# Pair rows of a recommendation tower: gathered whole and moved to the quadrants by copies on the SP queue

## The edit

The rows of a unit are gathered whole by one indirect DMA into a landing place, and 16 copies on the SP queue take the quarters of its four blocks of 32 items to the quadrants of the buffer that `turn` reads. The turns come in the order of `TURNS`, by half of the batch, at new places in VectorE's order, and the copies stand between the weight loads at `SHUFFLE_AT`. Up to turn 11 there are two landing places, then one. Some operand halves move by a few steps.

```diff
+TURNS = tuple((2 * side + e, 2 * half + u) for side in range(2) for half in range(2) for e in range(2) for u in range(2)
+              ) + tuple((e, u) for e in (4, 5) for u in range(BT))
+TURN_SLOTS = (5, 6, 7, 8, 9, 10, 11, 12, 19, 20, 21, 22, 23, 25, 27, 29, 44, 45, 46, 48, 50, 52, 54, 56)
+ROWS_RING = 2
+TWO_PLACES = 12
+def raw_place(n):
+    return n % 2 if n < TWO_PLACES else 0
+def load_after(slot):
+    return next(n for n in range(RAW, len(LOADS)) if FREED[n - RAW][2] > slot)
+SHUFFLE_AT = tuple(load_after(TURN_SLOTS[n - ROWS_RING] + 2 if n >= ROWS_RING else 2 * n + 4) for n in range(len(TURNS)))
...
         def _(sp):
+            def to_quadrants(n):
+                sp.wait_ge(rows_in[n % 4], rows_pair(n))
+                if n >= ROWS_RING:
+                    sp.wait_ge(turned, n - ROWS_RING + 1)
+                for a in range(P // SQ):
+                    for q in range(QUARTERS):
+                        sp.dma_start(rows[SQ * q:SQ * q + SQ, n % ROWS_RING, QW * a:QW * a + QW],
+                                     row_places[raw_place(n)][SQ * a:SQ * a + SQ, QW * q:QW * q + QW]
+                                     ).then_inc(row_quadrants[n % 4], 16)
             for n, chunk in enumerate(LOADS):
+                for t, load in enumerate(SHUFFLE_AT):
+                    if load == n:
+                        to_quadrants(t)
...
-            def gather_unit(p, u):
-                if BT * p + u >= 2:
-                    pool.wait_ge(turned, BT * p + u - 1)
-                dst = rows[:, u % 2, :].rearrange("p (g w) -> p g w", w=QW)
-                for i in range(PER_UNIT):
-                    g = PER_UNIT * u + i
-                    nc.gpsimd.indirect_dma_start(
-                        out=dst[:, i, :], out_offset=None, in_=row_quarters,
-                        in_offset=bass.IndirectOffsetOnAxis(ap=pair_index[:, p, g:g + 1], axis=0),
-                        bounds_check=ROWS * QUARTERS - 1, oob_is_err=False).then_inc(rows_in[u], 16)
+            def gather_unit(n):
+                p, u = TURNS[n]
+                before = raw_before(n)
+                if before is not None:
+                    pool.wait_ge(row_quadrants[before % 4], quadrants_in(before))
+                gather_rows(row_places[raw_place(n)][:], pair_index[:, p, u:u + 1], rows_in[n % 4])
...
-            for p in range(2):
-                for u in range(BT):
-                    gather_unit(p, u)
-            gather_unit(2, 0)
-            gather_unit(2, 1)
-            for p in range(2):
-                gather_not(p, C11, nt_a[C11])
...
+            for n in range(13):
+                gather_unit(n)
+            gather_both(0, C11, nt_a[C11])
+            gather_unit(13)
+            gather_both(1, C11, nt_b[C11])
+            gather_unit(14)
+            gather_unit(15)
...
-                two(turn, 2 * stage, 0)
+                turn(n + 3)
                 weight_lo(q + 11)
                 two(add_c22, stage, 0)
+                turn(n + 4)
...
-            turn(3, 2)
             weight_lo(q + 2)
-            turn(3, 3)
             weight_lo(q + 3)
+            turn(15)
...
             weight_sums(q + 19)
-            two(turn, 4, 0)
             weight_lo(q + 19)
             unit_lo(j + 11)
+            turn(17)
             weight_lo(q + 20)
-            turn(4, 2)
+            turn(18)
             weight_lo(q + 21)
-            turn(4, 3)
             two(add_c22, AND, 0)
```

More of the change, by code:

```diff
@@ L26 @@
 SQ = 32
-GROUPS = B // SQ
-PER_UNIT = GROUPS // BT
+PER_UNIT = P // SQ
 DENSE = 16
@@ L143, in when, with turns_until, raw_before @@
     return 2 * slot_of(stage, kind, HALVES[stage] - 1, m // 2) + m % 2 + 1
+TURNS = tuple((2 * side + e, 2 * half + u) for side in range(2) for half in range(2) for e in range(2) for u in range(2)
[3 more added lines that the diff above has]
+TWO_PLACES = 12
+LAST_UNIT_THERE = {0: 4, 4: 6, 8: 11, 12: 13, 16: 21, 20: 23}
+def turns_until(p, half):
+    return TURNS.index((p, 2 * half + 1)) + 1
+def raw_place(n):
+    return n % 2 if n < TWO_PLACES else 0
+def raw_before(n):
+    return next((m for m in range(n - 1, -1, -1) if raw_place(m) == raw_place(n)), None)
 def raw_freed():
@@ L149, in raw_freed @@
     for q, s in enumerate(SLOTS):
+        known = len(freed)
         if s.kind == P6:
@@ L160, in raw_freed @@
             freed.append(("w", q + 1))
+        freed[known:] = [(*f, q) for f in freed[known:]]
     return freed
@@ L170 @@
 FREED = raw_freed()
+def load_after(slot):
+    return next(n for n in range(RAW, len(LOADS)) if FREED[n - RAW][2] > slot)
+SHUFFLE_AT = tuple(load_after(TURN_SLOTS[n - ROWS_RING] + 2 if n >= ROWS_RING else 2 * n + 4) for n in range(len(TURNS)))
 C_BN1, C_BN2, C_BA1, C_BA2, C_BO1, C_BO2, C_BT1, C_BT2, C_W3, PARAMS = 0, 8, 16, 24, 32, 40, 48, 52, 54, 56
-K_VOC, K_LAST, K_BASE, K_IOTA, K_QUADRANT, K_NT, CONSTS = 0, 8, 16, 24, 32, 33, 34
-HEAD_IDS = (BT + GROUPS) * FIELDS
+K_VOC, K_LAST, K_BASE, K_IOTA, K_NT, CONSTS = 0, 8, 16, 24, 32, 33
+HEAD_IDS = BT * FIELDS
 HEAD = HEAD_IDS + PICKED + CONSTS
@@ L184 @@
 ROWS_AT = KEEP_AT + 16384
-A_AT = ROWS_AT + 8192
+A_AT = ROWS_AT + (ROWS_RING + 1) * H * 4
 B_AT = A_AT + 32768
@@ L201, in constants @@
     row[:, K_IOTA:K_IOTA + 8] = np.arange(8)
-    row[:, K_QUADRANT] = np.arange(P) // SQ
     row[:, K_NT] = np.arange(P) + int(BIG)
@@ L228, in build @@
         keep = over("keep", [P, 4, CHUNK], KEEP_AT)
-        rows = over("rows", [P, 2, H], ROWS_AT)
+        rows = over("rows", [P, ROWS_RING, H], ROWS_AT)
+        row_places = (over("row_place", [P, H], ROWS_AT + ROWS_RING * H * 4), over("row_place_two", [P, H], KEEP_AT + 8192))
         x_raw = over("x_raw", [P, 4, 4 * B], A_AT)
@@ L258, in build @@
         head_i = sb("head_i", [P, HEAD], I32)
-        row_id = sb("row_id", [P, BT + GROUPS, FIELDS])
+        row_id = sb("row_id", [P, BT, FIELDS])
         not_index = sb("not_index", [P, 2, BT], U32)
-        pair_index = sb("pair_index", [P, PAIR_ELEMENTS, GROUPS], U32)
+        pair_index = sb("pair_index", [P, PAIR_ELEMENTS, BT], U32)
         nt_index = sb("nt_index", [P, PAIR_ELEMENTS], U32)
@@ L273, in build @@
         not_row = scratch[:, 0, 192:192 + 2 * BT].rearrange("p (s t) -> p s t", s=2)
-        pair_row = scratch[:, 0, 256:256 + PAIR_ELEMENTS * GROUPS].rearrange("p (s t) -> p s t", s=PAIR_ELEMENTS)
+        pair_row = scratch[:, 0, 256:256 + PAIR_ELEMENTS * BT].rearrange("p (s t) -> p s t", s=PAIR_ELEMENTS)
         pick = scratch[:, 1, 0:PICKED * FIELDS].rearrange("p (s f) -> p s f", s=PICKED)
@@ L282, in build @@
         fld_neg = scratch[:, 4, 0:PICKED]
-        pair_work = scratch[:, 5:7, :].rearrange("p t b -> p (t b)")[:, 0:PAIR_ELEMENTS * GROUPS * FIELDS]
+        pair_work = scratch[:, 5, 0:PAIR_ELEMENTS * BT * FIELDS]
         def halves(ap):
@@ L335, in and_block @@
             return and_raw[0 if n in (C11, C22) else 1][:, 0 if n in (C11, C21) else 1, :]
-        row_quarters = tables.rearrange("r (q w) -> (r q) w", q=QUARTERS)
         head_in = sem("head_in")
@@ L348, in build @@
         rows_in = [sem(f"rows_in{s}") for s in range(4)]
+        row_quadrants = [sem(f"row_quadrants{s}") for s in range(4)]
         flipped = sem("flipped")
@@ L399, in build, with rows_pair, quadrants_in @@
         block_ctx = ctx.enter_context(nc.Block())
-        def rows_pair(p):
-            return 16 * PER_UNIT * (p + 1)
+        def rows_pair(n):
+            return 16 * (n // 4 + 1)
+        def quadrants_in(n):
+            return 16 * QUARTERS * PER_UNIT * (n // 4 + 1)
         def rows_rest(field):
-            return rows_pair(PAIR_ELEMENTS - 1) + 16 * (field + 1)
+            return rows_pair(len(TURNS) - 1) + 16 * (field + 1)
         def loaded(engine, n):
@@ L440, in _ @@
                 if n >= RAW:
-                    by, count = FREED[n - RAW]
+                    by, count, _ = FREED[n - RAW]
                     sp.wait_ge(s_done if by == "s" else w_ready, count)
@@ L460, in gather_rows @@
                     bounds_check=ROWS - 1, oob_is_err=False).then_inc(done, 16)
-            def gather_unit(p, u):
-                if BT * p + u >= 2:
-                    pool.wait_ge(turned, BT * p + u - 1)
-                dst = rows[:, u % 2, :].rearrange("p (g w) -> p g w", w=QW)
-                for i in range(PER_UNIT):
-                    g = PER_UNIT * u + i
-                    nc.gpsimd.indirect_dma_start(
-                        out=dst[:, i, :], out_offset=None, in_=row_quarters,
-                        in_offset=bass.IndirectOffsetOnAxis(ap=pair_index[:, p, g:g + 1], axis=0),
-                        bounds_check=ROWS * QUARTERS - 1, oob_is_err=False).then_inc(rows_in[u], 16)
+            def gather_unit(n):
[4 more added lines that the diff above has]
+                gather_rows(row_places[raw_place(n)][:], pair_index[:, p, u:u + 1], rows_in[n % 4])
             def gather_not(p, n, done):
                 mu, half = n // 2, n % 2
```

(110 more changed lines are left out.)

## What the kernel has to compute

```python
e = jnp.stack([tbl_0[ids[:, 0]], ..., tbl_7[ids[:, 7]]], axis=1)      # (512, 8, 1024)
x_not = jnp.take(field_vectors, not_idx, axis=1)                      # fields 2, 3
t = jnp.tanh(jax.nn.relu(x_not @ Wn1 + bn1) @ Wn2 + bn2)
iv = field_vectors.at[:, not_idx, :].set(t)
def pair_fuse(pairs, W1, b1, W2, b2):
    v = jnp.concatenate([jnp.take(iv, pairs[:, 0], axis=1), jnp.take(iv, pairs[:, 1], axis=1)], axis=-1)
    return jax.nn.relu(v @ W1 + b1) @ W2 + b2
and_out = pair_fuse(and_pairs, Wa1, ba1, Wa2, ba2)                    # pairs (0, 1), (2, 3)
or_out = pair_fuse(or_pairs, Wo1, bo1, Wo2, bo2)                      # pair (4, 5)
...
sum_res = and_out.sum(axis=1) + or_out.sum(axis=1) + jnp.einsum('bfh,f->bh', iv, remaining)
z = sum_res / count
h = jnp.maximum(jnp.concatenate([z, dense_ctx], axis=1) @ W_top1 + b_top1, 0.0)
h = jnp.maximum(h @ W_top2 + b_top2, 0.0)
y = h @ W_top3
```

## Baseline

| what | before |
|---|---|
| measured | 575.28 us (574.4 to 575.31) |
| profiled execution, span | 574.91 us, 573.1 us |
| TensorE matmul busy | 534.6 us (93%) |
| VectorE, ScalarE, GpSimd busy | 395.6, 235.7, 227.7 us |
| chain that ended last, by engine | PE 70%, DVE 9%, issue 7%, DMA 6%, ACT 4%, POOL 3% |
| gathers of quarter rows (line 469) | 96, 125.0 us on GpSimd, 1,302 ns each |
| weight loads (line 443) | 109 of 512 KB, median 3.3 us to landing |
| copies `rest_in<-rest_acc` on GpSimd's queue (line 543) | 16 of 128 KB, median 565 ns to issue, 10.6 us to landing |
| TensorE waited longest for | w_lo 14.9 us (7 times), bop 11.5 us (once), not_rows 7.2 us (twice) |

### Its profile

One profiled execution on the slowest core, in us unless ns is written; L12 is line 12 of the kernel. 1 busy time (PEld: TensorE's weight loads), 2 busy tenths in 40 slices (PEclk: granted clock), 3 DMA queues, 4 the chain that ended last, 5 costly groups with the idle time before them and its releaser, 6 DMA issues.

```text
span 573.1 us, 6187 instructions
## 1 busy us (share of the span) xinstructions
PE 534.6 (93%) x2352; PEld 440.6 (77%) x2352; DVE 395.6 (69%) x364; ACT 235.7 (41%) x280; POOL 227.7 (40%) x183
## 2 busy tenths in 40 slices
PE   4899999699998929999999959999999999999998
PEld 4787788588887718878887848788888888888886
DVE  7468797489895547697957756788898553986531
ACT  3656765265662334433436334444124622121132
POOL 4710048731577788700005885443785060000000
PEclk8799999989999969999999979999999999999999
DMA  7861553045766456543446434243329697333000
GB/s 237 306 237 68 174 191 104 24 160 202 243 205 235 160 183 209 183 144 127 148 146 202 156 116 151 75 126 102 118 80 327 248 336 183 112 108 110 2 0 0
DMA packets 33117, 89.38 MB, mean 156 GB/s; under 512 B 11232, under 2 KB 11360, under 8 KB 33088
## 3 DMA queue, kind: packets, MB, share of 16 engines
q1 hardware_dynamic: 15984, 57.26, 29.8%
q0 software_dynamic: 14592, 23.12, 12.9%
q10 hardware_dynamic: 2512, 8.61, 3.9%
HBM read 107.81 MB, written 4.20 MB: 195 GB/s over the span
## 4 chain that ended last, share of the span: by engine, by line
PE 70%; DVE 9%; issue 7%; DMA 6%; ACT 4%; POOL 3%; POOLq 0%; ACTq 0%; DVEq 0%
PE gemm L1301 23%; PE gemm L1303 23%; PE gemm L1302 23%; DMA rows<-tables,pair_index 4%; ACT bop L564 3%; POOL rows L469 2%; DVE bop L961 2%; DVE w_lo L951 2%; PE gemm L1308 1%; DVE el_a L1017 1%; DMA not_rows<-tables,not_index 1%; ACT w_hi L558 1%; DMA el_a<-nt_rows,nt_index 1%; DVE el_b L1017 1%; DVE keep L947 1%
## 5 line engine op out<-in xcount | busy, mean ns | idle before, releaser
L1301 PE MATMUL gemm<-bop,w_hi 128*128 128x512 f32 x576 | 228.5, 397 | 26.9 <-DVE w_lo L951 14.9
L1302 PE MATMUL gemm<-bop,w_hi 128*128 128x512 f32 x576 | 226.3, 393 | 0.0
L1303 PE MATMUL gemm<-bop,w_lo 128*128 128x512 f32 x576 | 226.3, 393 | 0.0
L469 POOL DMA_INDIRECT rows<-tables,pair_index x96 | 125.0, 1302 | 167.9 <-DVE el_a L1017 138.3
L1301 PEld LDWEIGHTS gemm<-bop,w_hi 128*128 128x128 f32 x576 | 109.6, 190 | 53.8 <-DVE w_lo L951 18.7
L558 ACT ACTIVATE w_hi<-w_raw 128x1024 fp32r<-128x1024 f32 x77 | 81.1, 1058 | 162.9 <-PE gemm L1301 133.8
L951 DVE TENSOR_TENSOR w_lo<-w_raw,w_hi 128x1024 fp32r<-128x1024 f32 x77 | 93.7, 1218 | 58.3 <-ACT w_hi L558 58.3
L1303 PEld LDWEIGHTS gemm<-bop,w_lo 128*128 128x128 f32 x576 | 109.4, 190 | 23.2
L1302 PEld LDWEIGHTS gemm<-bop,w_hi 128*128 128x128 f32 x576 | 109.7, 191 | 22.4
L457 POOL DMA_INDIRECT rest_in<-tables,rest_index x32 | 47.9, 1498 | 37.6 <-DVE rest_acc L1187 13.0
L558 ACT ACTIVATE w_hi<-keep 128x1024 fp32r<-128x1024 f32 x16 | 17.0, 1060 | 62.5 <-DVE keep L942 41.6
(11 more groups left out here) (146 smaller groups left out, 584.9 us busy)
## 6 DMA issues: line engine op xcount, KB each, us to landing
w_raw<-weights SPq DMA_DIRECT2D x109, 512.0 KB, 3.3
nt_again<-nt_rows ACTq DMA_DIRECT2D x4, 1024.0 KB, 10.2
nt_rows<-nt_even ACTq DMA_DIRECT2D x2, 1024.0 KB, 5.5
nt_rows<-nt_odd ACTq DMA_DIRECT2D x2, 1024.0 KB, 4.4
rest_in<-rest_acc POOLq DMA_DIRECT2D x16, 128.0 KB, 10.6
rows<-tables,pair_index POOLq DMA_INDIRECT x96
rest_in<-tables,rest_index POOLq DMA_INDIRECT x32
el_a<-nt_rows,nt_index POOLq DMA_INDIRECT x16, 3.8
```

Source lines behind the costliest of these rows:

```text
L469: nc.gpsimd.indirect_dma_start(out=dst[:, i, :], out_offset=None, in_=row_quarters, in_offset=bass.IndirectOffsetOnAxis(ap=pair_index[:, p ...
L1301: first = nc.tensor.matmul(bank, wh, high, start=start, stop=False, skip_group_check=goes_on)
L1302: nc.tensor.matmul(bank, wh, low, start=False, stop=False, skip_group_check=goes_on)
L1303: return first, nc.tensor.matmul(bank, wl, high, start=False, stop=stop, skip_group_check=goes_on)
```

## A guess before measuring

TensorE was taken to bound the kernel nearly everywhere, short by 7.1, 15.3 and 9.8 us in three stretches, together 32 us. With about 10 us staying, 22 us gained gave 553 us, range 544 to 567.

## Timing with the edit

The kernel now needs 17.9% more time.

The changed kernel takes 678.0 us (median of 4 runs, 675.82 to 680.06) against 575.12 us for the kernel before on the same chip: a ratio of 1.1791, 95% interval 1.1746 to 1.1836. It is slower by 103 us.

What follows compares the result with a forecast made beforehand.

Steps and rivals of the forecast that it cites:

- The price of an issue, 0.328 us: On the queue that loads weights, each of a unit's 16 copies was to take 0.328 us to issue, 5.2 us together.
- the queue would be nearly full, but the weights keep pace: With one turn to a slot, 5.2 us of copies against some 5.4 us; weights lose their lead but should keep pace.
- about 10 of 32 us would stay: From turn 12 on, one landing place puts gather, copy and transpose in series; about 10 of 32 us of waiting stays.
- The way to the other side: Strongest slower case: issues cost 0.55 us, 8.8 us a unit; 15 dense slots lose about 45 us, 588 us; slower 0.11.
- 32 us in three stretches: TensorE shortfalls at 100-120, 180-220 and 320-360 us, worth 7.1, 15.3 and 9.8 us, while VectorE awaits quarter-row gathers.
- Where waiting stays: The first stretch should nearly vanish; some waiting stays in the other two, about 10 us in all.

## Afterwards

### Why the prediction was wrong

The prediction was 553 us with a range of 544 to 567 and a chance of 0.86 of faster; the kernel took 678.0 us against 575.12.

The main cause: a unit's rows go to the quadrants in 16 copies that one queue issues one after the other, 0.63 us apart (0.591 us each and 0.04 us between), 10.0 us to a unit. TensorE needs 5.3 us for a slot. The weight loads stand in the same queue, and VectorE's transposes stand in its order ahead of the weight halves. Where a unit is turned at every slot, all of it therefore runs at about 10.7 us to a slot. Later, with one landing place for the gathered rows and a turn to two slots (10.7 us), the same 10 us stand in series with the landing and the next gather: 16.3 to 17.6 us to a unit. From the first to the last transpose of its three groups of eight the changed kernel takes 74.5, 85.8 and 97.7 us; with the same order of turns, but the rows gathered by quarters and no copies, they are 46.7, 55.3 and 63.9 us.

That the issues are what costs, and not the bytes, the runs show in order of the time that a unit holds the queue: with the full bytes in 4 copies of 128 partitions, 2.4 us, the kernel took 555.57 us; with 8 of the 16 copies left out, 4.95 us, 571.58 us; with all 16 reading HBM in place of SBUF, 7.33 us, 624.3 us; the change itself, 10.0 us, 678.0 us; and with all 16 at half the bytes, again 10.0 us, 678.7 us. The runs with copies left out, narrowed, straight or from HBM leave out part of the computation, and each is one run.

- **The price of an issue, 0.328 us, was the first term that failed.** It was read from the weight loads, which mostly wait before they issue and read HBM. A copy from SBUF, issued right behind another, takes 0.591 us, 1.8 times as much; the same 16 issues with HBM as the source take 0.421 us. So a unit holds the queue for 10.0 us and not 5.2. Part of this stood in the trace of the kernel before, whose first weight load is issued right behind another DMA and takes 0.42 us:

```profile
1.19 0.42 SPq L443 DMA_DIRECT2D w_raw<-weights  x1
```

- **That the queue would be nearly full, but the weights keep pace, failed with it.** At 10 us to a unit TensorE's waits for weight halves went from 14.9 to 80.8 us. The sum was also short at its own price: 16 issues are 5.2 us, and the slot's own weight load, another 0.33 us, makes 5.6 us against a slot of 5.3 to 5.4 us. At that price it would have cost little, as far as a run shows: with 8 copies, 4.95 us to a unit, the waits for weight halves were 9.3 us.
- **That about 10 of 32 us would stay, because gather, copy and transpose follow each other with one landing place, was too little at the price assumed for the copies.** With 8 copies, close to the assumed 5.2 us to a unit, the kernel took 571.58 us (one run), 5 us under the median of the one before on that chip and not 22. Against the run with 4 copies its three groups of eight transposes take 2.9, 5.5 and 7.4 us longer, most of it where there is one landing place: there a unit takes 11.2 to 13.8 us where two slots last 10.7.
- **The way to the other side was named, but too small.** At 0.55 us an issue the prediction had 588 us, from 3 us lost at each of 15 dense slots. A unit with its weight load takes 10.7 us, so a dense slot loses about 5 us. The series of copies, landing and gather at one landing place, some 6 us over the two slots, was not in it. And behind the waits TensorE's granted clock is lower (0.81 to 0.87 in the 60 us from 80 us on, where the full 2.4 GHz is 1.00), which adds 27.5 us of busy time. TensorE's idle time, longer by 73.4 us, and this make the 100.9 us between the profiled spans.
- **That the gathers by quarters caused the gaps of the kernel before, 32 us in three stretches, of which 22 were to be won, was right in size, as far as one run shows it.** The 4 straight copies leave out the move to other quadrants, so that run is a bound and no kernel: 22.7 us gained (one run against one; 13 runs of the kernel before on the other chip spread over 6 us), with 2.7 us of waits for weight halves left of 14.9. The new order of the turns with the gathers by quarters as before gained only 0.6% (573.49 us), so the order alone does not win it.
- **Where waiting stays was half right.** Of the three stretches it was to stay in the second, where the AND products begin, and in the third, some 10 us in all. With 4 copies to a unit the third fills, and the second still lacks 54 of its matmul records (46 and 80 in two windows of 90), 12 us of the 15.3 before; that the total fits is luck in part. TensorE's one long wait for a moving operand there was 11.5 us before, 18.9 us after, and 9.7 us with 4 copies. It was 10.7 us without any landing place too, so the landing place is not its only reason; which part it has is open.

The rivals fell. Bytes: half of them, and 678.7 us, and a copy of 32 KB lands 1.8 us after its issue. The pieces of 1,024 bytes: as many in the run with 4 copies, 555.57 us. The new places of the turns: 573.49 us with them alone. The longer chain from gather to turn: with 4 copies it fits into its slots, and it costs only on top of the copies' issue time. When the 16 copies were shared between the SP queue and GpSimd's, the kernel took 608.3 us; much of what was left there is the gather of the next unit, for which the SP queue waited 89.9 us. What keeps an issue from SBUF at 0.6 us whatever its size is not settled by these runs.

The Trainium skill, "DMA: Bandwidth & Descriptors", section "Rules for kernel authors", advises one large transfer in place of many small ones, and says that spreading DMAs over engines saves only issue time. The traces agree: the issue time is what the 16 copies cost (4 large ones took 555.57 us in place of 678.0), and sharing them over two queues took some 70 us off.

### What to carry to other kernels

Count the issues on a queue as work of that queue: all issues to a step, the loads it already carries among them, times the price of that very kind of issue when they follow back to back, against the length of the step. Bytes and time to landing say nothing of it: copies of 16, 32 and 128 KB cost this queue the same 0.6 us. And where a buffer has one place, add the issue time to what it stands in series with: at 4.95 us of copies to a unit the weights kept pace, but copies, landing and gather in series took 11.2 to 13.8 us where the step was 10.7, and most of the gain was gone.

### What the runs showed of the hardware

- On the SP queue an issue with a source in SBUF, right behind another, takes 0.591 us for 32 partitions of 512 or 1,024 bytes and 0.602 us for 128 partitions of 1,024 bytes (medians). With a source in HBM it is 0.421 us for 32 partitions. After a pause it is 0.51 us for 32 partitions from SBUF, 0.31 to 0.33 us for 32 partitions from HBM, and 0.328 us for a weight load of 512 KB.
- An issue right behind others is lengthened by them: a weight load behind SBUF copies takes 0.58 us, behind copies from HBM 0.42 us.
- GpSimd's queue issues the same SBUF copy faster, 8 in 3.96 us:

```profile
81.37 3.96 POOL L556 DMA_DIRECT2D rows<-row_place_two  x8
```
